# Language model layer: the low-rank term of the embedding as one matmul a sequence, with the LoRA rows gathered twice

## The diff under test

The three passes are laid side by side in the contraction dimension. The LoRA rows are gathered twice, to columns 0 to 15 and 64 to 79 of the zeroed tile, so the transposed tile a_T has their high half in partitions 0 to 15 and 64 to 79; VectorE writes the low half to partitions 32 to 47. B is loaded three times, to partitions 0, 32 and 64, the last of which then gets its low half. One matmul a sequence (two a pair in place of six) makes the sum of the three products. The order of the work on every engine stays as it was.

```diff
--- before.py
+++ after.py
@@ -74,6 +74,7 @@
 PADS_IN_BLOCK = {A_GROUPS + 1: (0, 1, 2), A_GROUPS + 2: (3, 4), A_GROUPS + 3: (5, 6)}
 TABLE_STEPS = 13
 CONSTS = 36
+HIGH_ROW, LOW_ROW, HIGH_AGAIN = 0, 32, 64
 LOW_AT = 32
 
 
@@ -186,7 +187,7 @@
     head_sel = sb("head_sel", [HEADS, KC, P])
     idx = sb("idx", [P, SEQS], I32)
 
-    lora_b = sb("lora_b", [P, 2, D], F32R)
+    lora_b = sb("lora_b", [P, D], F32R)
     attn_w = sb("attn_w", [P, 2, 4, KC, D], F32R)
     piece = sb("piece", [P, PIECE])
     minus_half = sb("minus_half", [P, 2])
@@ -195,7 +196,7 @@
     flat_rows = ln["first_rows"][:].rearrange("p t r -> p (t r)")
     emb_rows = flat_rows[:, 0:2 * D].rearrange("p (s d) -> p s d", s=2)
     a_rows = flat_rows[:, 2 * D:2 * D + 2 * P].rearrange("p (s m) -> p s m", s=2)
-    a_T = sb("a_T", [P, 2, 2 * P], F32R)
+    a_T = sb("a_T", [P, 2 * P], F32R)
     stats = sb("stats", [P, 2, 6])
     mean_var = sb("mean_var", [P, 2, 2])
     var_eps = sb("var_eps", [P, 2])
@@ -254,7 +255,8 @@
         sp.dma_start(probs[:].rearrange("p a b -> p (a b)"), attn_w_d).then_inc(w_in, 16)
 
         sp.wait_ge(zeros_set, 1)
-        sp.dma_start(xn[0:RANK, 0, :], lora_b_d).then_inc(b_in, 16)
+        for row in (HIGH_ROW, LOW_ROW, HIGH_AGAIN):
+            sp.dma_start(xn[row:row + RANK, 0, :], lora_b_d).then_inc(b_in, 16)
         sp.dma_start(mask[:], const_d[:, 0:P]).then_inc(const_in, 16)
         sp.dma_start(parity[:], const_d[:, P:P + 2]).then_inc(const_in, 16)
         sp.dma_start(head_sel[:], const_d[0:HEADS, P + 2:P + 2 + KC * P].rearrange("h (c m) -> h c m", c=KC)
@@ -273,8 +275,9 @@
             need_before(pool, idx_in, 16, (idx_copied, pair + 1))
             for s in range(2):
                 at = bass.IndirectOffsetOnAxis(ap=idx_pair[:, s:s + 1], axis=0)
-                nc.gpsimd.indirect_dma_start(out=a_rows[:, s, 0:RANK], out_offset=None, in_=lora_a_d,
-                                             in_offset=at).then_inc(a_in, 16)
+                for col in (HIGH_ROW, HIGH_AGAIN):
+                    nc.gpsimd.indirect_dma_start(out=a_rows[:, s, col:col + RANK], out_offset=None, in_=lora_a_d,
+                                                 in_offset=at).then_inc(a_in, 16)
             for s in range(2):
                 at = bass.IndirectOffsetOnAxis(ap=idx_pair[:, s:s + 1], axis=0)
                 nc.gpsimd.indirect_dma_start(out=emb_rows[:, s, :], out_offset=None, in_=emb_d,
@@ -327,7 +330,7 @@
     @block.tensor
     def _(pe):
         def turn_a(pair):
-            pe.wait_ge(a_in, 32 * (pair + 1))
+            pe.wait_ge(a_in, 64 * (pair + 1))
             for s in range(2):
                 mm = nc.tensor.transpose(attn_ps[:, D + s * P:D + (s + 1) * P], a_rows[:, s, :], ident[:])
             mm.then_inc(a_turned, 1)
@@ -336,9 +339,8 @@
             pe.wait_ge(a_out, pair + 1)
             need(pe, turn_odd_out, 4 * (pair - 1))
             for s in range(2):
-                for n, (a, b) in enumerate(PASSES):
-                    mm = nc.tensor.matmul(turn_ps[1][:, s * D:(s + 1) * D], a_T[:, a, s * P:(s + 1) * P],
-                                          lora_b[:, b], start=(n == 0), stop=(n == 2))
+                mm = nc.tensor.matmul(turn_ps[1][:, s * D:(s + 1) * D], a_T[:, s * P:(s + 1) * P], lora_b[:],
+                                      start=True, stop=True)
             mm.then_inc(lora_done, 1)
 
         def turn_x(pair):
@@ -565,8 +567,8 @@
         def low_a(pair):
             dve.wait_ge(a_hi, pair + 1)
             need(dve, lora_done, pair)
-            nc.vector.tensor_tensor(a_T[:, 1], attn_ps[:, D:D + 2 * P], a_T[:, 0].bitcast(F32),
-                                    ALU.subtract).then_inc(a_out, 1)
+            nc.vector.tensor_tensor(a_T[LOW_ROW:LOW_ROW + RANK, :], attn_ps[HIGH_ROW:HIGH_ROW + RANK, D:D + 2 * P],
+                                    a_T[HIGH_ROW:HIGH_ROW + RANK, :].bitcast(F32), ALU.subtract).then_inc(a_out, 1)
 
         def embed(pair):
 
@@ -633,12 +635,13 @@
                     scalar=parity[:, e:e + 1], in1=kT[:, 0, :, e, :].bitcast(F32), op0=ALU.mult, op1=ALU.subtract)
             last.then_inc(k_lo, 1)
 
-        dve.wait_ge(b_in, 16)
+        dve.wait_ge(b_in, 48)
         dve.wait_ge(zeros_set, 1)
-        nc.vector.tensor_scalar(lora_b[:, 0], xn[:, 0, :], LORA_SCALE, None, ALU.mult).then_inc(b_scaled, 1)
+        nc.vector.tensor_scalar(lora_b[:], xn[:, 0, :], LORA_SCALE, None, ALU.mult).then_inc(b_scaled, 1)
         dve.wait_ge(b_scaled, 1)
-        nc.vector.scalar_tensor_tensor(out=lora_b[:, 1], in0=xn[:, 0, :], scalar=LORA_SCALE,
-                                       in1=lora_b[:, 0].bitcast(F32), op0=ALU.mult,
+        again = slice(HIGH_AGAIN, HIGH_AGAIN + RANK)
+        nc.vector.scalar_tensor_tensor(out=lora_b[again, :], in0=xn[again, 0, :], scalar=LORA_SCALE,
+                                       in1=lora_b[again, :].bitcast(F32), op0=ALU.mult,
                                        op1=ALU.subtract).then_inc(b_scaled, 1)
         dve.wait_ge(const_in, 64)
         dve.wait_ge(zeros_set, 5)
@@ -746,7 +749,7 @@
             act.wait_ge(a_turned, pair + 1)
             need(act, out_done, out_before)
             need(act, lora_done, pair)
-            nc.scalar.activation(a_T[:, 0], attn_ps[:, D:D + 2 * P], ACT.Copy).then_inc(a_hi, 1)
+            nc.scalar.activation(a_T[:], attn_ps[:, D:D + 2 * P], ACT.Copy).then_inc(a_hi, 1)
 
         def high_x(pair):
             act.wait_ge(x_turned, pair + 1)
```

## The computation

```python
h = W[x] + 2.0 * (A[x] @ B)                 # A[x]: 128 x 16 a sequence, B: 16 x 256
h = h + attention(layernorm(h))             # causal, 16 heads of 16, four 256 x 256 projections
h = h + experts(layernorm(h))               # shared expert and 4 of 16 routed experts
```

## The kernel as it stood

| what | value |
|---|---|
| median of 3 runs | 1394.13 us (1393.66 to 1398.01) |
| the profiled execution's own time | 1390.96 us |
| its span | 1389.1 us |
| granted TensorE clock, mean | 0.992 |
| PE busy | 1327.8 us (96%) |
| PEld busy | 1141.8 us (82%) |
| DVE busy | 1087.6 us (78%) |
| ACT busy | 945.3 us (68%) |
| POOL busy | 597.9 us (43%) |
| 60 to 660 us (attention): PE, DVE, ACT, POOL busy | 584.2, 560.5, 534.7, 171.3 us |

### Its profile

One profiled execution on the slowest core, in us unless ns is written; L12 is line 12 of the kernel. 1 busy time (PEld: TensorE's weight loads), 2 busy tenths in 40 slices (PEclk: granted clock), 3 DMA queues, 4 the chain that ended last, 5 costly groups with the idle time before them and its releaser, 6 DMA issues.

```text
span 1389.1 us, 37309 instructions
## 1 busy us (share of the span) xinstructions
PE 1327.8 (96%) x11044; PEld 1141.8 (82%) x11044; DVE 1087.6 (78%) x4792; ACT 945.3 (68%) x3316; POOL 597.9 (43%) x690
## 2 busy tenths in 40 slices
PE   4999999999999999999799999999999999999996
PEld 3888888888888888887588888887888888888885
DVE  4999999999999999999587777778766556655563
ACT  3898889889888988888555545655545545545453
POOL 4233233223323322331135454445547876665565
PEclk9999999999999999999899999999999999999999
DMA  1110011011000101100012222222346766666664
GB/s 57 27 27 18 22 27 27 15 26 26 19 22 27 27 14 26 27 19 14 9 51 98 86 74 86 86 81 79 104 101 120 133 119 109 104 107 103 108 104 64
DMA packets 66865, 83.11 MB, mean 60 GB/s; under 512 B 10192, under 2 KB 59760, under 8 KB 66544
## 3 DMA queue, kind: packets, MB, share of 16 engines
q0 software_dynamic: 32384, 47.29, 17.7%
q1 hardware_dynamic: 34288, 33.43, 8.6%
HBM read 33.94 MB, written 46.74 MB: 58 GB/s over the span
## 4 chain that ended last, share of the span: by engine, by line
PE 41%; issue 3%; POOL 2%; DMA 2%; DVE 1%; ACT 1%; POOLq 0%; ACTq 0%; SPq 0%; DVEq 0%
PE gate_ps L1216 10%; PE gate_ps L1144 6%; PE out_ps L1156 6%; PE up_ps L1144 6%; PE out_ps L1240 5%; DMA out<-silu,xs 2%; POOL out L1039 2%; PE up_ps L1229 2%; PE misc_ps L1103 1%; PE misc_ps L1110 1%; PE aux_ps L1202 1%; PE misc_ps L1202 1%; PE aux_ps L1126 1%; PE aux_ps L1117 0%; DMA xs<-expert_rows 0%
## 5 line engine op out<-in xcount | busy, mean ns | idle before, releaser
L725 ACT ACTIVATE probs<-probs,neg_max 128x128 f32<-128x128 f32 x1024 | 396.5, 391 | 24.0 <-DVE recip L543 17.2
L1039 POOL DMA_INDIRECT out<-silu,xs x140 | 216.9, 1549 | 132.1 <-ACT silu L1681 105.1
L535 DVE CUSTOM_DVE_ANT_0 probs<-scores_ps,mask 128x128 f32<-128x128 f32 x1024 | 228.2, 281 | 11.1 <-issue 10.1
L725 ACT ACTIVATION_READ_ACCUMULATOR probs<-probs,neg_max 128x1 f32 x1024 | 194.7, 190 | 0.0
L1216 PE MATMUL gate_ps<-ffn_hi,xT 128*128 x560 | 193.1, 405 | 0.2 <-DVE xT L1538 0.2
L286 POOL TENSOR_TENSOR rstd<-var_eps,minus_half 128x2 f32<-128x2 f32 x32 | 23.2, 725 | 385.0 <-DVE var_eps L592 385.0
L405 PE MATMUL turn_ps<-ident,probs 128*128 128x128 f32 x1024 | 148.6, 278 | 5.5 <-ACT probs L725 3.0
L405 PEld LDWEIGHTS turn_ps<-ident,probs 128*128 128x128 f32 x1024 | 113.3, 142 | 25.6 <-issue 25.1
L1681 ACT ACTIVATE silu<-out_ps 128x256 f32<-128x256 f32 x140 | 53.8, 384 | 112.8 <-DMA out<-silu,xs 92.6
L394 PE MATMUL scores_ps<-kT,qT 32*128 32x256 f32 x1536 | 124.2, 293 | 6.5 <-issue 5.5
L1216 PEld LDWEIGHTS gate_ps<-ffn_hi,xT 128*128 128x128 f32 x560 | 105.3, 188 | 21.2 <-issue 0.4
(11 more groups left out here) (203 smaller groups left out, 3573.5 us busy)
## 6 DMA issues: line engine op xcount, KB each, us to landing
xs<-expert_rows SPq DMA_DIRECT2D x140, 132.0 KB, 2.4
out<-h SPq DMA_DIRECT2D x16, 512.0 KB, 4.4
piece<-in_ffn_w SPq DMA_DIRECT2D x32, 144.0 KB, 2.1
out<-silu,xs POOLq DMA_INDIRECT x140, 3.9
expert_rows<-later_rows,slot_int POOLq DMA_INDIRECT x80, 2.4
probs<-in_attn_w SPq DMA_DIRECT2D x1, 1024.0 KB, 5.3
first_rows<-in_lora_a,idx_pair POOLq DMA_INDIRECT x64, 2.4
first_rows<-in_emb,idx_pair POOLq DMA_INDIRECT x64, 2.8
```

The lines of the kernel that those rows point to most:

```text
L535: last = nc.vector.tensor_tensor_reduce(probs[:, 4 * g + j, :], scores_ps[g][:, j * P:(j + 1) * P], mask[:], 1.0, NEVER, ALU.add, ALU.min, ...
L725: last = nc.scalar.activation(probs[:, j, :], probs[:, j, :], ACT.Exp, bias=neg_max[:, j:j + 1], scale=-1.0, accum_out=sums[:, j:j + 1])
L1039: nc.gpsimd.indirect_dma_start(out=out_d, out_offset=at, in_=silu[:, t % 2, D:2 * D], in_offset=None, compute_op=ALU.add).then_inc(result_ ...
```

## Forecast, written ahead of the run

The attention loop was taken as bound by whichever wait ends last behind the low-rank matmuls (TensorE busy 97%, VectorE 93%). Start +1.5 us less 0 to 2 us in the loop made about +0.5 us: 1394.5 us, between 1388 and 1399.

## Timing with the edit

New time over old: 1.007, so slower.

The changed kernel takes 1403.91 us (median of 6 runs, 1402.59 to 1408.56), the kernel before 1394.62 us beside it (median of 6, 1391.82 to 1398.01). The ratio is 1.007, 95% interval 1.005 to 1.009: slower by 0.7%, some 9.3 us, outside the predicted range.

What follows compares the result with a forecast made beforehand.

Steps and rivals of the forecast that it cites:

- the matmuls are off the path: Attention loop: four removed matmuls (0.56 us a pair) only make TensorE wait longer for xn; gain about 0, perhaps 1-2 us.
- The strongest way to the other side: Wait for xn comes only from TensorE's earlier work: pair shortens by most of 0.56 us, about 1379 us; over 0.3% faster: 0.15.
- VectorE's chain keeps its length: Attention loop: nothing of VectorE's chain gets shorter; the low half of a_T keeps 256 columns on fewer partitions; about 0 us.
- The stretch without gaps: VectorE in the attention loop: no gap from the masks at 351.87 us through embedding sum, statistics and norm to xn at 355.39.
- The start: Kernel start: last LoRA gather moves from 5.40 to about 8.0 us, delaying the embedding sum; less 1.0 us for matmuls, about +1.5 us.
- GpSimd's added gathers cost nothing in the loop: Attention loop: two more gathers a pair, some 1.3 us apart each, are hidden in GpSimd's idle time of about 12 us a pair.

## Looking back

### Why the prediction was wrong

**The main cause of the slower time** is VectorE's subtraction that makes the low half of a_T. It now reads partitions 0 to 15 and writes partitions 32 to 47, and VectorE neither starts it before the mask ahead of it has ended nor starts the next instruction before it has ended. This costs 0.23 us a pair, ahead of a reciprocal that TensorE waits for. With only this subtraction changed in the old kernel, the period of a pair went from 20.22 to 20.45 us and the time up by 0.51% (0.32 to 0.71%), about 7 us. The changed kernel has a period of 20.39 us; with its subtraction on the same 16 partitions but not shifted, the period was 20.15 us.

The section "Two Vector instructions with no wait between them" of the Trainium skill's page "VectorE: DVE Perf Modes" gives this, as a model: an instruction whose output starts in another group of 32 partitions than the last output into the same memory is held until every earlier VectorE instruction has finished. The trace agrees, for the shifted one and for the one behind it, which goes back to the first group: the subtraction starts 0.04 us after the mask ahead of it has ended (0.02 us after the read of the mask's accumulator), the next one 0.04 us after the subtraction has ended, and the unshifted subtraction on 16 partitions starts while the mask is still running.

**That the matmuls are off the path: right.** The prediction said that TensorE would only wait longer for the normed rows, and that the four removed matmuls of six are worth about 0 us in the loop, perhaps 1 or 2 us through ScalarE. Left out alone from the old kernel they took 0.06 us off the period of 20.22 us, about 1.7 us over the loop; with each of the two matmuls left in the changed kernel made three times over, the period rose by 0.07 us. The way is the one named: in the kernel before, ScalarE copied the high half of xT (the turned normed rows) straight behind its own exponents, 0.11 us after TensorE's transposes had ended; with the four matmuls left out it arrives earlier, waits 0.30 us for them and starts 0.04 us after their end. The strongest way to the other side, most of 0.56 us a pair, did not come. Two readings on this way were off without harm: the four matmuls gave back 0.47 us a pair of TensorE's time and not 0.56 (six took 0.91 us to the start of what follows, two 0.43 us), and the transposes had waited for the normed rows in 27 of 32 pairs and not 30, as three of the 30 waits were second waits in the same pairs.

**That VectorE's chain keeps its length: wrong.** This is the step that failed: the prediction said that nothing in VectorE's chain changes but that the subtraction covers fewer partitions, and put its cost at nothing. It cost 0.23 us a pair. The prediction looked at the subtraction's own duration, which has to do with the 256 columns and did stay the same (0.42 and 0.41 us), and took "on fewer partitions" as free. The cost does not stand in the duration of any instruction. It stands in the distance from one start to the next, and the prediction never asked how much the instructions of VectorE overlap: 0.07 to 0.08 us with each neighbour, in the rows of the kernel before. The stretch without gaps that it had found on VectorE begins only behind the subtraction, after idle times of 0.24 and 0.33 us; it did not ask which later work the subtraction holds up.

**The chain from there.** The reciprocal of the sums stands two instructions behind the subtraction, TensorE turns it ahead of the scores, and VectorE's next masks wait for the scores. The loss of 0.23 us goes through all of it. In the three profiles with the shifted subtraction TensorE idles 0.33 to 0.34 us (medians) ahead of loading the reciprocal, in the other five 0.09 to 0.11 us; and VectorE idles 0.54 to 0.56 us ahead of those masks in the three, 0.31 to 0.32 us in the five. Less the 0.06 us that the missing matmuls give, this makes the 0.17 us a pair that the traces show, about 5.0 us over 29 pairs.

**The start: right in part, too small in size.** The prediction gave +1.5 us for the later gathers. They delayed the first embedding sum by 1.34 us; the wait that ended last there was that for the embedding rows, gathered behind the four LoRA gathers, and not the one for the low-rank term that the prediction followed. In the changed kernel with its subtraction unshifted, where the clock stayed up, the third pair was 1.2 us late. But the third pair was 3.1 us late in the changed kernel. The rest, some 2 us, goes with TensorE at the lower granted clock, 1.2 GHz for 6.8 us from 33.1 us on, where the old kernel had 2.4 GHz: twelve matmuls there took 2.90 us in place of 1.67. With 3.4 us of it, in the changed kernel with the subtraction over 128 partitions and unshifted, the third pair was 1.9 us late. The doubled gathers alone, on the old kernel, gave the same fall and 3.3 us; with the shifted subtraction alone there was none. TensorE was less busy ahead of it: of the first 32 us, 11.87 to 12.66 us in the five profiles with doubled gathers, 14.17 to 14.87 us in the three without. None of the three shows the fall; of the five, three show 6.8 us of it, one 3.4 us and one none; this last was busy for 12.39 us, between the others, so the busy time does not order the five. That the idler start brings the fall is argued from this and not shown, since no run changed it alone, and how often it falls in executions that were not profiled stays open.

**The sum.** The first norm of the expert block starts 8.8 us later: about 1.2 us from the later gathers, 2 us from the clock and 5.7 us from the loop, against 9.3 us between the measured medians. The forecast had +1.5 us from the start and 0 to 2 us of gain from the loop. Of the loop's 5.7 us, about 0.6 us are one pair, in which a late gather pushed GpSimd's work beside a cast of VectorE that then took 0.93 us in place of 0.29. All three profiles in which the two fell together show such a longer instruction, and none of the other five does; why the gather was late stays open. Otherwise GpSimd's added gathers cost nothing in the loop, as forecast: with them alone the period stayed at 20.22 us.

### What to carry to other kernels

An engine's instruction has a price in the distance from start to start as well as in its duration: before an instruction is moved to other partitions, look in the timeline at how far its neighbours overlap it, since a write to partitions 32 and up between writes that start at partition 0 cost this kernel both overlaps, 0.23 us. An edit that makes an instruction smaller is to be priced too, and the price is looked for in what waits for the results behind it: here 0.23 us ahead of a reciprocal went through TensorE's scores to the next masks, and outweighed four matmuls of an engine that was 97% busy. Extra work in a pipeline's start should be priced with TensorE's clock in view, as a delay of 1.2 us there came, in three of five profiles, with about 2 us more at half clock.

### What the runs showed of the hardware

- A VectorE subtraction of 256 columns took 0.41 us on 16 partitions and 0.42 us on 128. From its start to the next instruction's start passed 0.34 us in both, but 0.44 to 0.45 us when it wrote to partitions 32 to 47 what it read from 0 to 15; and it then itself started 0.33 us after the mask ahead of it, not 0.21 us.
- In the start, with doubled gathers, TensorE's clock fell to 1.2 GHz for 3.4 or 6.8 us near 33 us in four of five profiles, though it worked on: in the changed kernel it was busy 3.80 of the 5 us from 30 us on, and 4.76 of the next 5 us.
- A TensorE that was busy 97% of the loop gained 0.06 to 0.07 us a pair from four matmuls fewer, of the 0.47 us that they had taken up.
- A VectorE cast of 128 x 256 numbers, 0.29 us elsewhere, took 0.93 us in the one pair where a GpSimd subtraction of 0.80 us started 0.02 us ahead of it.
